# Layer 0's experts of chunk c + 2 spread over the whole of chunk c, between the parts of the chain to the next recurrence

## The chip, the cores and the metric

One core of a Trainium2 chip runs the whole program in one launch. The metric is the device time of the launch in microseconds (us). The kernel before was run three times: 1500.32, 1512.78 and 1517.42 us, median 1512.78. The page and the trace come from one further, profiled execution of the same program.

TensorE (PE) does the matrix products, VectorE (DVE) and GpSimd (POOL) the elementwise work, ScalarE (ACT) the activations and the loads of the experts' weights, SyncE (SP) issues the other transfers. Each engine works through its own list of instructions in order; semaphores join the lists.

## The reference

A decoder of two layers, float32, batch B = 4, T = 512 tokens of D = 128 numbers each. The change touches two pieces:

- **Layer 0's feed-forward (8 experts, 512 hidden numbers each).** x is normalised; a router of 9 columns (8 experts and a skip) gives a softmax; the two largest are kept as gates; x += gate_skip * normalised x, and for each expert x += gate_e * (gelu(xn @ w1[e]) @ w2[e]). All 8 experts are computed for all tokens.
- **Layer 1's first attention, a recurrence over tokens.** From the normalised x and its shift by one token come seven mixes, each multiplied by a 128 x 128 weight (r, w, k, v, a, b, gate). a and b are normalised per head. A state of 8 x 8 per head and sequence (16 heads, 4 sequences) is decayed by w, corrected by (state . a) b, added to by v k, and read by r. Its output is normalised per head, gated, multiplied by W_o and added to x.

After these come layer 1's cross attention and its experts, which are not touched.

## The kernel before, in words

The tokens are cut into NT = 4 chunks of 128 positions; a chunk holds these positions of all four sequences, so a tile is 128 x 512. Attention of layer 0 runs first (until about 615 us). Then comes one block in which, for chunk c, three things are done for different chunks at once. The order of each engine's list is written out by hand (the functions under `@block.tensor`, L2190, `@block.vector`, L2292, `@block.scalar`, L2497 and `@block.gpsimd`, L2566).

1. **The recurrence of chunk c**, on DVE: `dve_steps(dve, c, t0, t1)` (L1117) does 4 tokens in four dependent instructions (L1135, L1138, L1141, L1145), 32 such steps per chunk. A step needs `terms` from POOL (`pool_inputs`, L1113) for its block of 16 tokens. After each block POOL multiplies out the outputs (`pool_products`, L1161 to L1176), and DVE sums them in the middle of the next block (`dve_outputs`, L1188, after tokens 12, 28, 44, 60, 76, 92, 108 and 124 of a chunk). A figure such as `dve_steps(dve, c, 92, 96)` is a range of tokens in the chunk.
2. **The chain to the sequences of chunk c + 1**: norm of x (DVE statistics, POOL for 1/sqrt in `pool_norm`, DVE again), `pe_rec_turn` (transposes), `act_rec_turn`, `pool_rec_before`, seven mixes on DVE (`dve_rec_mix`, L924) each followed by a product on PE (L902), activations (`act_rec`, L947 to L965), sums of squares on PE (L906), `dve_rec_norms`, a square root on ACT, `dve_rec_inverse`, a spread on PE (L912), `dve_rec_units`; then three folds j = 2, 3, 4 which combine tokens in groups of four (`pool_fold`, `pe_fold`, `dve_fold`, `act_fold`); then SP writes the results to memory and loads them back in the layout of the recurrence (`sp_rec`). The first step of chunk c + 1 waits for that load.
3. **Layer 0's experts**: for each expert e of a chunk PE does `pe_up0` (L775, four pieces of 128 x 512, of which the third waits for the gelu of the first), ACT four gelus (`act_gelu0`, L868), PE `pe_down0` (L785, 16 small products), DVE `dve_add0` (L844, four adds). Before them stands the router (`pe_route0` in two parts, `dve_route0_logits`, `act_route0`, `dve_route0`, `dve_skip0`). Two banks hold down's results, so down of expert e waits for the add of e - 2. `act_gelu0` of an expert also issues the load of the weights two experts on.

Chunk c + 1 must have all 8 experts added before the chain to its sequences can begin. In the kernel before, during chunk c: the adds of experts 4 to 7 of chunk c + 1 stand after tokens 8, 16, 24 and 32, the mixes at token 52, the folds at tokens 76, 84 and 92, the router of chunk c + 2 beside the folds, and the adds of experts 0 to 3 of chunk c + 2 at tokens 104, 112, 120 and 128. PE does the experts in one stretch, after the last fold and until the norm of chunk c + 1. From chunk 1 on, the recurrence's output of chunk c - 1 is normalised and projected in the same loop (`pe_out1` with its parts mean, var, spread and wo, L1213 to L1232; `dve_out1_...`; `act_out1`). In chunk 2, which has no chunk c + 2, the context of the cross attention is prepared instead (`pe_ctx1`, L1310 to L1318, `dve_ctx1`, `act_ctx1`).

## Time and profile before

| | us |
|---|---|
| median of three runs (lowest, highest) | 1512.78 (1500.32, 1517.42) |
| the profiled execution | 1510.49 |
| its span | 1508.7 |
| PE busy in the span | 1267.3 (84%) |
| DVE busy | 958.9 (64%) |
| ACT busy | 651.5 (43%) |
| POOL busy | 425.8 (28%) |
| mean granted clock of PE | 0.833 |
| first and last step of the recurrence end (starts of L1145) | 770.6 and 1316.5 |

The span is the time from the first to the last instruction in the profile; the execution's own time is 1.8 us longer. Busy shares are means over stages with different limits: in the attention of layer 0 (until about 615 us) PE leads, in the stage of the recurrence DVE. The granted clock is 1.0 at 2.4 GHz and 0.5 at 1.2 GHz.

### The profile page before, as it was taken

The page shows a single profiled execution, that of the slowest core. Times are in us where ns is not written, and L with a number is a line of the kernel's source. Part 1 is how long each engine was busy: PE and PEld are TensorE (multiplying, and loading weights), DVE is VectorE, ACT ScalarE, POOL GpSimd, SP SyncE. Part 2 cuts the span into 40 slices and gives each one's busy share as a digit, 9 for nine tenths or more (in the row PEclk, how much of TensorE's full clock was granted, in tenths as well). Part 3 has the DMA queues.
Part 4 walks back from the last instruction along what each step waited for, and adds up shares of the span by engine and source line. Part 5 has one row for each costly group of instructions (what it writes and reads, how often), then busy time and mean ns, then how long its engine had stood idle before and what let it go on. Part 6 is the DMA issues. An engine that isn't in the chain of part 4 may idle for free.

```text
span 1508.7 us, 24116 instructions
## 1 busy us (share of the span) xinstructions
PE 1267.3 (84%) x8732; PEld 714.5 (47%) x8732; DVE 958.9 (64%) x2471; ACT 651.5 (43%) x1330; POOL 425.8 (28%) x711
## 2 busy tenths in 40 slices
PE   4999999999999999798954796696736798768877
PEld 2344444444444443575642474365416686645421
DVE  6566666666665660214269789788865777746665
ACT  0355565565665655234212332141214444625655
POOL 2132332000000000100436644744563212312434
PEclk8799999999999999699977896698755656665865
DMA  3000000000000001121430440161032200020111
GB/s 103 16 3 16 17 19 2 17 2 18 2 17 2 2 2 57 46 70 49 107 72 7 108 126 7 36 156 50 7 81 39 70 1 8 1 78 1 65 64 70
DMA packets 55893, 60.86 MB, mean 40 GB/s; under 512 B 6448, under 2 KB 41296, under 8 KB 54592
## 3 DMA queue, kind: packets, MB, share of 16 engines
q1 hardware_dynamic: 47464, 44.24, 11.3%
q10 hardware_dynamic: 8312, 15.09, 3.4%
q8 instruction: 70, 1.15, 0.3%
q14 instruction: 47, 0.39, 0.1%
HBM read 45.22 MB, written 8.26 MB: 35 GB/s over the span
## 4 chain that ended last, share of the span: by engine, by line
PE 31%; DVE 11%; POOL 6%; issue 5%; ACT 5%; SPq 1%; DMA 1%; ACTq 0%; POOLq 0%; DVEq 0%
PE st_bank L785 6%; PE st_bank L775 3%; PE pv_bank L775 3%; ACT p L1562 2%; PE st_bank L1458 2%; PE st_bank L1439 1%; DVE terms L1141 1%; DVE terms L1135 1%; DVE hist L1145 1%; PE mix_bank L1458 1%; PE st_bank L1787 1%; PE smax_bank L902 1%; POOL xi L1044 1%; PE st_bank L1472 1%; DVE sums L1138 1%
## 5 line engine op out<-in xcount | busy, mean ns | idle before, releaser
L643 ACT ACTIVATE probs<-st_bank 128x512 f32<-128x512 f32 (+3 forms) x576 | 271.8, 524 | 205.9 <-PE st_bank L470 204.6
L470 PE MATMUL st_bank<-q_t,k_t 32*128 32x512 f32 (+4 forms) x1152 | 306.9, 569 | 0.3 <-ACT probs L643 0.2
L450 PE MATMUL smax_bank<-k_t,q_t 32*128 32x512 f32 (+3 forms) x490 | 178.8, 568 | 6.3 <-DMA k_t<-qk_f 5.6
L494 PE MATMUL pv_bank<-probs,v_aug 128*32 128x256 f32 (+5 forms) x2048 | 155.9, 377 | 2.4 <-ACT heads_T L655 1.8
L470 PEld LDWEIGHTS st_bank<-q_t,k_t 32*128 32x128 f32 (+1 forms) x1152 | 104.8, 179 | 97.8 <-ACT probs L643 47.8
L450 PE MATMUL mix_bank<-k_t,q_t 32*128 32x512 f32 (+3 forms) x270 | 140.2, 600 | 0.2 <-DVE turn_a L567 0.2
L785 PEld LDWEIGHTS st_bank<-down,hidden 128*128 128x128 f32 x1024 | 123.3, 198 | 23.6 <-DVE x_sb L844 11.7
L450 PE MATMUL st_bank<-k_t,q_t 32*128 32x512 f32 (+3 forms) x264 | 133.9, 588 | 0.0
L785 PE MATMUL st_bank<-down,hidden 128*128 128x128 f32 x1024 | 123.6, 281 | 10.6 <-DVE x_sb L844 10.6
L668 POOL TENSOR_SCALAR sdev<-meanvar 128x4 f32<-128x4 f32 x24 | 7.3, 305 | 384.0 <-DVE meanvar L545 384.0
L585 DVE TENSOR_REDUCE mx<-smax_bank 128x1 f32<-128x512 f32 x127 | 84.1, 685 | 40.1 <-PE smax_bank L450 20.7
L494 PEld LDWEIGHTS pv_bank<-probs,v_aug 128*32 128x32 f32 (+1 forms) x2048 | 40.9, 108 | 143.8 <-ACT probs L643 63.4
L693 POOL TENSOR_SCALAR_AFFINE_SELECT probs<-probs 128x256 f32<-128x256 f32 x128 | 52.6, 411 | 151.6 <-ACT probs L643 151.6
L868 ACT ACTIVATE hidden<-st_bank 128x512 f32<-128x512 f32 x64 | 38.2, 597 | 114.5 <-PE st_bank L775 114.4
L1145 DVE TENSOR_REDUCE hist<-terms 128x32 f32<-128x288 f32 x128 | 83.1, 649 | 4.4
L1161 POOL TENSOR_TENSOR o_prod<-hist,seqs 128x96 f32<-128x96 f32 x31 | 14.0, 452 | 252.7 <-DVE hist L1145 252.7
L844 DVE SCALAR_TENSOR_TENSOR x_sb<-st_bank,gates,x_sb 128x128 f32<-128x128 f32 x128 | 35.9, 343 | 72.6 <-PE st_bank L785 72.6
L775 PE MATMUL st_bank<-x_T,up 128*128 128x512 f32 x128 | 75.0, 670 | 6.1 <-ACT hidden L868 6.0
L775 PE MATMUL pv_bank<-x_T,up 128*128 128x512 f32 x128 | 69.6, 627 | 0.0
L1141 DVE TENSOR_TENSOR terms<-sums,seqs 128x128 f32<-128x128 f32 x128 | 65.6, 512 | 4.4
L1562 ACT ACTIVATE p<-p,neg 128x77 f32<-128x77 f32 x192 | 49.1, 346 | 44.3 <-DVE neg L1524 44.3
L582 DVE CUSTOM_DVE_ANT_0 junk<-smax_bank,later 128x128 bf16<-128x128 f32 (+3 forms) x118 | 50.6, 451 | 25.6 <-PE mix_bank L450 12.8
(386 smaller groups left out, 2701.4 us busy)
## 6 DMA issues: line engine op xcount, KB each, us to landing
w_all<-scr_w SPq DMA_DIRECT2D x8, 1024.0 KB, 6.1
up<-in_up ACTq DMA_DIRECT2D x28, 256.0 KB, 2.9
down<-in_down ACTq DMA_DIRECT2D x28, 256.0 KB, 3.2
seqs<-scr_seq SPq DMA_DIRECT2D x24, 256.0 KB, 7.2
scr_seq<-dense SPq DMA_DIRECT2D x16, 256.0 KB, 2.4
seq_aw<-scr_aw SPq DMA_DIRECT2D x8, 320.0 KB, 9.1
q_t<-qk_f SPq DMA_DIRECT2D x32, 64.0 KB, 2.1
scr_aw<-sq SPq DMA_DIRECT2D x4, 320.0 KB, 3.0
```

The source lines that it names most:

```text
L450: m = pe.matmul(to[:, 0:w], q_t[at, g, qt * P:(qt + 1) * P], k_t[at, g, 0:w], start=True, stop=True)
L470: pe.matmul(score_banks[u % 3][0:kn, 0:T - q0], k_t[at, g, k0:k0 + kn], q_t[at, g, q0:T], start=True, stop=True).then_inc(a.st, 1)
L494: m = pe.matmul(pv_bank[32 * j:32 * j + 32, q0 + at:q0 + at + w], v_aug[0:kn, kt, 4 * g + j, :], probs[0:kn, (2 * v + j // 2) % NPR, j % 2 ...
L582: dve.tensor_tensor_reduce(junk[:, (2 * p + k) % 4, 0:w], src[:, 0:w], later[:, T - w:T], 1.0, -3e38, ALU.add, ALU.max, mx[:, G % 2, qt, j ...
L585: dve.tensor_reduce(mx[:, G % 2, qt, j:j + 1], src, AX.X, ALU.max).then_inc(a.mx_done, 1)
L643: act.activation(probs[0:kn, q % NPR, k, 0:T - q0], score_banks[u % 3][0:kn, 0:T - q0], ACT.Exp).then_inc(a.ex, 1)
L693: pool.affine_select(tri, tri, [[0, 2], [1, P]], ALU.is_ge, zero, base=0, channel_multiplier=-1).then_inc(a.cut, 1)
L775: pe.matmul(up_bank[k % 2], up0[:, g % WS, n * P:(n + 1) * P], x0_T[:, :], start=True, stop=True).then_inc(f.up, 1)
L785: m = pe.matmul(y_bank[g % 2][:, b * P:(b + 1) * P], hidden[:, g % 2, n, b * P:(b + 1) * P], down0[:, g % WS, n, :], start=(n == 0), stop= ...
L1141: dve.tensor_tensor(terms[:, buf, q, Q + 1:2 * Q + 1, :, :], sums[:, buf, q, :, :].unsqueeze(3).to_broadcast(wide), seq_of(blk, B_)[:, :, ...
L1145: dve.tensor_reduce(hist[:, buf, q, :, :], terms[:, buf, q, Q:3 * Q + 1, :, :].rearrange("p x i k -> p i k x"), AX.X, ALU.add).then_inc(r. ...
L1562: act.activation(p1[:, b % 2, h, :], p1[:, b % 2, h, :], ACT.Exp, bias=neg1[:, b % 2, h:h + 1]).then_inc(z.ex, 1)
```

## The change

The experts of chunk c + 2 begin at the start of chunk c. During chunk c stand now, on DVE, the adds of experts 6 and 7 of chunk c + 1 (after tokens 8 and 16) and those of experts 0 to 5 of chunk c + 2 (after tokens 28, 36, 52, 60, 72 and 84), with chunk c + 2's norm after token 4, its logits after token 12 and its gates after token 16. The norm of chunk c + 1 stands after token 24, its mixes after tokens 40 and 44, its folds after tokens 68, 80 and 88. PE's work of the chain, one function before, is three now (`pe_rec_proj`, `pe_rec_sums`, `pe_rec_spread`), and one down and one up of an expert stand between each two parts. On ACT the square root of the chain is a function of its own (`act_rec_root`), with gelus before and after it. On POOL the norm of chunk c + 2 moves to the first block of chunk c, the norm of chunk c + 1 and `pool_rec_before` to the second, fold 2 to the fourth, folds 3 and 4 to the fifth. Experts 4 and 5 of chunk 1 are added before the first step of chunk 0. In chunk 2 there is no chunk c + 2, and `pe_ctx1` stands between wo and the seven products. The order of the norms follows (`NORMS`), and so do two waits. In the lists of the engines the lines taken out are left out here.

```diff
-        NORMS = "f0 f1 r0 r1 f2 r2 f3 r3 z0 z1 z2 m0 z3 m1 m2 m3".split()
+        NORMS = "f0 f1 r0 f2 r1 f3 r2 r3 z0 z1 z2 m0 z3 m1 m2 m3".split()
...
-                    pe.wait_ge(r.unit, per(c - 1, 2, 1))
+                    pe.wait_ge(r.unit, per(c - 2, 2, 2))
...
         def pe_rec_turn(pe, c):
-            pe.wait_ge(f.shift, max(2, c + 1))
+            pe.wait_ge(f.shift, min(c + 2, NT))
...
-        def pe_rec(pe, c):
+        def pe_rec_proj(pe, c):
             for n in range(7):
...
+        def pe_rec_sums(pe, c):
             for k in range(2):
                 pe.wait_ge(r.sq, per(c, 2, k + 1))
                 for b in range(B):
                     m = pe.matmul(mix[:, 0:P], pick_row(4 * k + b), sq[:, k, b * P:(b + 1) * P], start=(k + b == 0), stop=(k + b == B))
             m.then_inc(r.n2, 1)
+
+        def pe_rec_spread(pe, c):
             pe.wait_ge(r.inv, c + 1)
             pe.wait_ge(r.kept, per(c, 5, 5))
...
+        def act_rec_root(act, c):
             act.wait_ge(r.n2f, c + 1)
             act.activation(nrm_sd[:, :], nrm[:, :], ACT.Sqrt).then_inc(r.n2s, 1)
...
+            pe_rec_proj(pe, 0)
+            pe_rec_sums(pe, 0)
+            pe_rec_spread(pe, 0)
+            for e in range(1, 6):
+                if e < 4:
+                    pe_fold(pe, 0, e + 1)
                 pe_down0(pe, 1, e)
                 pe_up0(pe, 1, e + 2)
+            for c in range(NT - 1):
+                before, second = c > 0, c + 2 < NT
+                if second:
+                    pe_route0(pe, c + 2, 0)
+                pe_down0(pe, c + 1, 6)
+                if second:
+                    pe_route0(pe, c + 2, 1)
+                    pe_up0(pe, c + 2, 0)
+                pe_down0(pe, c + 1, 7)
+                if second:
                     pe_up0(pe, c + 2, 1)
+                if before:
+                    pe_out1(pe, c - 1, "mean")
+                if second:
+                    pe_down0(pe, c + 2, 0)
+                if before:
+                    pe_out1(pe, c - 1, "var")
+                if second:
+                    pe_up0(pe, c + 2, 2)
+                pe_rec_turn(pe, c + 1)
+                if before:
+                    pe_out1(pe, c - 1, "spread")
+                if second:
+                    pe_down0(pe, c + 2, 1)
+                if before:
+                    pe_out1(pe, c - 1, "wo")
+                if second:
+                    pe_up0(pe, c + 2, 3)
+                else:
+                    pe_ctx1(pe)
+                pe_rec_proj(pe, c + 1)
+                if second:
+                    pe_down0(pe, c + 2, 2)
+                    pe_up0(pe, c + 2, 4)
+                pe_rec_sums(pe, c + 1)
+                if second:
+                    pe_down0(pe, c + 2, 3)
+                    pe_up0(pe, c + 2, 5)
+                pe_rec_spread(pe, c + 1)
+                pe_fold(pe, c + 1, 2)
+                if second:
+                    pe_down0(pe, c + 2, 4)
+                    pe_up0(pe, c + 2, 6)
+                pe_fold(pe, c + 1, 3)
+                if second:
+                    pe_down0(pe, c + 2, 5)
+                    pe_up0(pe, c + 2, 7)
+                pe_fold(pe, c + 1, 4)
...
+            for e in range(1, 6):
+                if e < 4:
+                    dve_fold(dve, 0, e + 1)
                 dve_add0(dve, 1, e)
             for c in range(NT - 1):
                 before, second = c > 0, c + 2 < NT
+                if second:
+                    dve_norm_stats(dve, c + 2, f, chunk(c + 2))
+                dve_steps(dve, c, 0, 4)
+                if second:
+                    dve_norm0(dve, c + 2)
+                dve_steps(dve, c, 4, 8)
                 dve_add0(dve, c + 1, 6)
+                dve_steps(dve, c, 8, 12)
+                if second:
+                    dve_route0_logits(dve, c + 2)
+                dve_steps(dve, c, 12, 16)
                 dve_add0(dve, c + 1, 7)
                 dve.wait_ge(f.acc, per(c + 2, E0 * B, 0))
                 dve_norm_stats(dve, c + 1, r, chunk(c + 1))
+                if second:
+                    dve_route0(dve, c + 2)
+                dve_steps(dve, c, 16, 20)
+                if second:
+                    dve_skip0(dve, c + 2)
+                dve_steps(dve, c, 20, 24)
+                dve_norm_apply(dve, c + 1, r, chunk(c + 1))
+                if before:
+                    dve_out1_center(dve, c - 1)
+                dve_steps(dve, c, 24, 28)
+                if second:
+                    dve_add0(dve, c + 2, 0)
+                dve_steps(dve, c, 28, 32)
+                if before:
+                    dve_out1_inverse(dve, c - 1)
                 dve_steps(dve, c, 32, 36)
                 if before:
+                    dve_out1_norm(dve, c - 1)
+                if second:
+                    dve_add0(dve, c + 2, 1)
                 dve_steps(dve, c, 36, 40)
+                dve_rec_mix(dve, c + 1, range(4))
+                dve_steps(dve, c, 40, 44)
                 if before:
                     dve_out1_residual(dve, c - 1)
+                dve_rec_mix(dve, c + 1, range(4, 7))
+                dve_steps(dve, c, 44, 48)
+                if not second:
+                    dve_norm_stats(dve, 0, z, chunk(0))
+                    dve_ctx1(dve)
                 dve_steps(dve, c, 48, 52)
+                if second:
+                    dve_add0(dve, c + 2, 2)
+                dve_rec_norms(dve, c + 1)
                 dve_steps(dve, c, 52, 56)
+                dve_rec_inverse(dve, c + 1)
                 dve_steps(dve, c, 56, 60)
+                if second:
+                    dve_add0(dve, c + 2, 3)
                 else:
                     dve_norm_apply(dve, 0, z, chunk(0))
                 dve_rec_units(dve, c + 1)
+                dve_steps(dve, c, 60, 68)
                 dve_fold(dve, c + 1, 2)
+                dve_steps(dve, c, 68, 72)
+                if second:
+                    dve_add0(dve, c + 2, 4)
+                dve_steps(dve, c, 72, 80)
                 dve_fold(dve, c + 1, 3)
+                dve_steps(dve, c, 80, 84)
+                if second:
+                    dve_add0(dve, c + 2, 5)
+                dve_steps(dve, c, 84, 88)
                 dve_fold(dve, c + 1, 4)
                 if second:
...
+            act_rec_root(act, 0)
+            for e in range(3, E0):
+                if e < 6:
+                    act_fold(act, 0, e - 1)
                 act_gelu0(act, 1, e)
+            for c in range(NT - 1):
+                before, second = c > 0, c + 2 < NT
+                if second:
+                    act_route0(act, c + 2, 0)
+                    act_route0(act, c + 2, 1)
+                    act_gelu0(act, c + 2, 0)
+                    act_gelu0(act, c + 2, 1)
+                if before:
                     act_out1(act, c - 1, "square")
+                if second:
+                    act_gelu0(act, c + 2, 2)
+                if before:
                     act_out1(act, c - 1, "root")
+                act_rec_turn(act, c + 1)
+                if second:
+                    act_gelu0(act, c + 2, 3)
+                else:
+                    act_ctx1(act, 0)
+                act_rec(act, c + 1)
+                if second:
+                    act_gelu0(act, c + 2, 4)
+                act_rec_root(act, c + 1)
+                if second:
+                    act_gelu0(act, c + 2, 5)
+                act_fold(act, c + 1, 2)
+                if second:
+                    act_gelu0(act, c + 2, 6)
+                act_fold(act, c + 1, 3)
+                if second:
+                    act_gelu0(act, c + 2, 7)
+                act_fold(act, c + 1, 4)
...
+                if k == 0 and c + 2 < NT:
+                    pool_norm(pool, c + 2, f)
+                if k == 1 and c + 1 < NT:
                     pool_norm(pool, c + 1, r)
                     pool_rec_before(pool, c + 1)
+                if c == 2 and k == 2:
+                    pool_clear1(pool)
+                if c == 2 and k == 3:
+                    pool_norm(pool, 0, z)
+                if k == 3 and c + 1 < NT:
+                    pool_fold(pool, c + 1, 2)
                 if k == 4 and c + 1 < NT:
                     pool_fold(pool, c + 1, 3)
                     pool_fold(pool, c + 1, 4)
                 if c == 3 and k == 3:
                     pool_norm(pool, 2, z)
+                if c == 2 and k == 6:
                     pool_norm(pool, 1, z)
             pool_products(pool, NT * NB - 1)
             pool_norm(pool, 0, m1)
```

## Rows read from the trace of the kernel before

**Rows 1.** Busy time by stretch (us, busy and instructions of each engine, granted clock, DMA share, GB/s): the loops of chunks 0, 1, 2.
```profile
768.20:885.00 116.80, 73.94 (x321) 48.20 (x322) 102.18 (x240) 27.22 (x43) 68.79 (x117) 0.79 0.25 60
885.00:1013.50 128.50, 100.18 (x442) 65.89 (x440) 108.66 (x249) 36.65 (x58) 67.58 (x120) 0.80 0.29 71
1013.50:1114.00 100.50, 64.65 (x271) 42.02 (x270) 80.60 (x170) 19.02 (x31) 60.88 (x98) 0.73 0.09 27
```

**Rows 2.** Waits of DVE, 768 to 1114 us (in total, times, longest).
```profile
DVE terms L1135 <- POOL terms L1113: 21.6, 1, 21.6
DVE x_sb L844 <- PE st_bank L785: 10.7, 9, 1.9
DVE esum L807 <- ACT expd L856: 8.7, 2, 4.5
DVE xi L924 <- PE smax_bank L902: 6.9, 3, 5.6
DVE lmax L800 <- PE mix_bank L763: 6.8, 2, 4.3
DVE xi L1079 <- PE smax_bank L1062: 5.0, 1, 5.0
```

**Rows 3.** DVE's groups, 768 to 1114 us (busy us, mean ns of one).
```profile
L1145 DVE TENSOR_REDUCE hist<-terms 128x32 f32<-128x288 f32 x87 | 56.6, 651 | 3.0
L1141 DVE TENSOR_TENSOR terms<-sums,seqs 128x128 f32<-128x128 f32 x87 | 49.3, 567 | 3.0
L1135 DVE TENSOR_TENSOR terms<-hist,seq_aw 128x160 f32<-128x160 f32 x87 | 47.6, 548 | 1.3
L1138 DVE TENSOR_REDUCE sums<-terms 128x16 f32<-128x128 f32 x87 | 24.9, 286 | 3.0
L1188 DVE TENSOR_REDUCE o_seq<-o_prod 128x64 f32<-128x896 f32 x21 | 22.6, 1078 | 0.3 <-POOL o_prod L1176 0.3
L844 DVE SCALAR_TENSOR_TENSOR x_sb<-st_bank,gates,x_sb 128x128 f32<-128x128 f32 x80 | 22.4, 343 | 10.7 <-PE st_bank L785 10.7
```

**Rows 4.** The chain to the next sequences: SP's first write, the last loads' stretch.
```profile
849.60 0.37 SPq L981 DMA_DIRECT2D scr_seq<-dense  x1
...
876.00:877.00 1.00, 1.00 (x9) 0.82 (x8) 0.78 (x3) 0.00 (x0) 1.00 (x1) 1.00 0.11 37
```

**Rows 5.** PE's timeline: down after a pause; down, up, down; sums.
```profile
774.18 6.13 PE L785 MATMUL st_bank<-down,hidden 128*128 128x128 f32 x27 [10.60 <-DVE x_sb L844]
...
858.84 3.73 PE L785 MATMUL st_bank<-down,hidden 128*128 128x128 f32 x32
...
865.95 3.73 PE L785 MATMUL st_bank<-down,hidden 128*128 128x128 f32 x32
...
941.84 1.95 PE L906 MATMUL mix_bank<-sq,pick_in 128*128 128x128 f32 x16
```

**Rows 6.** ACT's timeline: table load, gelu; the issue of one of an expert's two loads.
```profile
853.46 1.28 ACT L868 ACT_TABLE_LOAD   x1
854.75 0.60 ACT L868 ACTIVATE hidden<-st_bank 128x512 f32<-128x512 f32 x1
...
862.98 0.45 ACTq L747 DMA_DIRECT2D down<-in_down  x1
```

**Rows 7.** POOL's timeline: products of a block, inputs of the next but one, 1/sqrt.
```profile
882.65 0.44 POOL L1161 TENSOR_TENSOR o_prod<-hist,seqs 128x96 f32<-128x96 f32 x1 [5.30 <-DVE hist L1145]
...
886.68 1.46 POOL L1113 TENSOR_TENSOR terms<-seq_v,seqs 128x512 f32<-128x512 f32 x1
...
918.39 1.04 POOL L670 TENSOR_TENSOR rstd<-sdev,neg_half 128x4 f32<-128x4 f32 x1
```

**Rows 8.** PE's timeline in chunk 2: wo, turn (the context follows it), products.
```profile
1053.45 0.79 PE L1231 MATMUL st_bank<-bo1a,one_row 1*128 1x128 f32 x2 [5.83 <-DVE o_n L1251]
...
1059.10 1.06 PE L725 MATMUL mix_bank<-ident,xn 128*128 128x128 f32 x4
...
1068.50 2.79 PE L902 MATMUL smax_bank<-xi,w1a 128*128 128x512 f32 x4
```

More of the change, by code:

```diff
@@ L2597, in _ @@
                     pool_norm(pool, 2, z)
-                if c == 2 and k == 3:
-                    pool_norm(pool, 0, z)
-                if c == 2 and k == 7:
+                if c == 2 and k == 6:
                     pool_norm(pool, 1, z)
```

120 lines of the change are left out of this document (10 added, 110 removed).

## The prediction, made before the changed kernel was run

> **What bounds the kernel now.** I read the page's busy shares first and then cut the span into stretches, since no engine leads in all of them. In the three loops of the recurrence [rows 1] DVE is busy 102.18 of 116.8, 108.66 of 128.5 and 80.60 of 100.5 us, with POOL at about 60% and PE under 80%: DVE's list leads, and what it waits for is the only time to be had. The rest of the kernel hangs on this list at one point: the cross attention needs the last fold of chunk 3's chain, which ends at 1114 us, where the third stretch ends. So I price the list from 768 to 1114 us, 346 us.
>
> The waits of DVE come next [rows 2]. The largest, 21.6 us, is the first load of the sequences, ahead of the first step. The others: 10.7 us in nine waits for `down`, 8.7 and 6.8 us for the router's exponential and logits (two chunks), 6.9 us for the seven products, of which 5.6 in chunk 2 behind the context, and 5.0 us for chunk 2's last fold. A step of 4 tokens costs 0.651 + 0.567 + 0.548 + 0.286 = 2.05 us, with the gaps 2.1; the sum over outputs 1.1; an expert's adds overlap and take 1.1 [rows 3].
>
> On PE a down and an up take 7.1 us, of which the down is 3.6 and the up 3.5 [rows 5] (7.11 from one start to the next, 858.84 and 865.95). DVE spends 2 x 2.1 + 1.1 = 5.3 us per expert in the stretch of experts, so PE sets the pace there and idles elsewhere. After a pause it runs slower: 27 products took 6.13 us where 32 took 3.73.
>
> **What goes.** The ends of the sum are given after each term.
> 1. The adds of experts 4 and 5 of chunk 1 move into the wait of 21.6 us: 2 x 1.1 = 2.2 us. PE has already done both downs there. They are covered by the load, which nothing of this chunk delays. In chunk 2 one step now stands behind the last fold and not before it: 2.1 us. Together 4.3.
> 2. The nine waits for down: 10.7 us.
> 3. The waits of the router: 8.7 + 6.8 = 15.5 us.
> 4. The two waits of chunk 2 for products and fold: 5.6 + 5.0 = 10.6 us.
> Sum 41.1 us. The number of adds, steps and router operations on DVE is otherwise the same.
>
> **What comes.** PE, ACT and POOL take their lists in order, and each piece of expert put between two parts of the chain is a piece that the chain waits for, unless DVE has as much to do.
> 1. *Norm of chunk 3 at the start of chunk 1.* POOL stands before it with the products of the last block (4.0 us, from 882.65 to 886.68), the inputs of the next (1.46) and the norm (about 1.5 with its 1.04) [rows 7]: 7.0 us. DVE has the statistics (1.2) and a step: 3.6 us of wait, once. In chunk 0 there are no products: 0.
> 2. *Expert 6 of chunk c + 1.* Its down stands behind the router's transposes, which wait for the norm. PE comes from a pause: between 3.6 us and the 6.1 of the slow row [rows 5], plus 0.3, less a step: 1.8 to 4.3. I take the middle, 3.0; twice 6.0.
> 3. *Expert 7 of chunk c + 1.* Its down stands behind up of expert 0 of chunk c + 2, whose third piece needs a gelu; on ACT this gelu stands behind the exponential, which waits for DVE's logits. From the logits on: exponential 0.3, issue of two weight loads 0.85, table load 1.28, gelu 0.60 [rows 6], two pieces of up 1.8, down 3.6, hand-overs 0.2: 8.6 us. DVE has one step: 6.5 us of wait, twice 13.0 (5.3 to 10 each). And the statistics for the chain to the next sequences stand behind this add.
> 4. *The norms (`dve_rec_norms`).* From the last mix: product 1.1, down 3.6, up 3.5 with 1.3 more for the table load of gelu, sums 1.95 [rows 5]: 11.4 us. DVE has two steps and an add, 5.3: 6.0 us, twice 12.0 (4.5 to 6.5 each).
> 5. *The units.* After the sums: down 3.6, up 4.8, half of the spread 1.1 = 9.5; DVE has 0.3 + 2.1 + 0.9 + 3.2 (a step with an output) + 1.1 = 7.5: 2.0, twice 4.0 (0 to 2.5 each).
> 6. *Folds.* Between folds 3 and 4 PE has 1.3 + 7.1 + 1.6 = 10 us, DVE about 8.5: 1.5, twice 3.0 (0 to 3 each).
> 7. *Output of chunk 0, in chunk 1.* The inverse waits for a gelu and a table load, about 1.4; the add of expert 1 of chunk 3 for a down that stands behind the spread, 1.7. The fourth mix waits for wo (5.65, from 1053.45 to 1059.10 [rows 8], at most half of it faster), up 4.8 and a product 1.1, beside DVE's 1.1 + 1.7 + 2.1 + 2.1 = 7.0: 4.6 down to 1.8, middle 3.2. Sum 6.3.
> 8. *The load of the next sequences.* From SP's first write at 849.60 to the last landing just after 876 [rows 4] are 26.5 us; the router's and the adds' work that covered it beside nine steps is gone from there. With 1.5 for the inputs and 0.3 before it I have 28.3, or about 27 since fewer loads of weights run beside. DVE has 10 steps, 3 outputs and the statistics of the norm, 21 + 3.2 + 1.2 = 25.4: 1.5, twice 3.0 (0 to 3 each).
> 9. *Chunk 2.* From the gate on: wo 5.65, then the context, 1068.50 - 1059.10 - 0.85 for the transposes = 8.55 [rows 8], a product 1.3, hand-overs 0.3 = 15.8. DVE has a step and three mixes, 4.2: 11.6, and 1.2 for fold and norm. 12.8 (10 to 14).
> Sum: 3.6 + 6.0 + 13.0 + 12.0 + 4.0 + 3.0 + 6.3 + 3.0 + 12.8 = 63.7 us. Waits of 0.3 to 0.8 us that stood at these places before and are now inside the new ones: 3.8 us off, 59.9.
>
> Net + 59.9 - 41.1 = + 18.8 us at the last fold. Behind it the load of chunk 3 and of the queries goes through SP as before, so it arrives at the end in full. 1510.49 + 18.8 = 1529.3 us. The profiled execution is 2.3 us under the median of the runs (1512.78) and inside their spread; I add nothing for that.
>
> A place where row and page differ is the table load, of which chunks 0 and 1 get more, since gelus now stand between sigmoids, roots and exponentials. The row shows 1.28 us, and the gelu behind it starts at 854.75, at once [rows 6]. The Trainium skill (ScalarE: Activation LUTs, What ACT_TABLE_LOAD costs) puts a drain of about 1.38 us on top of the 1.28 for each switch. By that page, an estimate, the three table loads in terms 3 to 5 would cost some 8 us more over two chunks, and the result would be 1537; the trace does not show the drain.
>
> **The rivals.**
> *A. The gaps are filled as the list intends; not slower.* Where POOL works beside DVE, single instructions of the step take longer, and DVE then has more to do between two parts of the chain than PE. If that covers terms 2, 4, 5, 6, 7 and 8, there remain 3.6 + 13.0 + 12.8 = 29.4: 1510.5 - 41.1 + 29.4 = 1499. It decides at the norms: a step would have to take 5 us and not 2.1 for two of them and an add to cover PE's 11.4. Against it is the mean of 2.05; for it, that part of these terms is small. Chance 0.17, of which 0.10 reach more than 1% faster.
> *B. PE keeps its full clock.* The granted clock is 0.79, 0.80 and 0.73 in the three stretches [rows 1], with pauses in all. With the experts spread, chunks 0 and 1 have few pauses. Term 2 falls to 1.8 each (- 2.4), term 3 to 5.8 each (- 1.4), term 7 to 4.9 (- 1.4), term 6 to nothing (- 3): 1521. Chance 0.15. The Trainium skill (TensorE: Matmul & The Clock Gate, HAM oscillation) says that bursts of products with pauses between them keep falling back to the half clock and advises to keep the engine fed; by that rule case B is the likelier one, with the same rows and the same 1521. I hold against it that the pauses at the start of each chunk stay, since PE has nothing between the last fold and the norm.
> *C. The slow clock and a busier transfer.* Terms 2, 3, 6 and 8 at their upper ends: + 2.6 + 7 + 3 + 3 = + 15.6, less some overlap: 1543. Chance 0.17.
> *D. The end does not hang on the last fold.* DVE could take the shift out of its own pauses in the cross attention, and the time stays at 1511. The scores of the first chunk wait for the queries' transfer, which SP issues behind chunk 3's load, so I give it 0.06.
> The forecast's own case, 1529, gets 0.45, its own range 1520 to 1538.
>
> **How the numbers follow.** One per cent (15 us) is about what a measurement can tell here from no change: above 1528 or under 1498. Slower by over 1%: C's 0.17 and two thirds of 0.45, together 0.47. Within 1%: a third of the forecast's, B, D and 0.07 of A, 0.43. Faster: 0.10. The range goes from 1502, near A, to 1546, just above C.
>
> **What would show it.** On DVE, new waits of about 6 us before the add of expert 7 (line of `dve_add0`, after token 16) and before the norms, twice each; one of over 10 us at the fourth mix in chunk 2; 3 to 4 us at the norm of chunk 3; the waits for logits and exponential gone. Loops of chunks 0 and 1 of about 129 and 144 us instead of 116.8 and 128.5, and a third stretch of about 92 instead of 100.5 up to the last fold. The first step at 768 as before. It is wrong if the last fold of chunk 3 ends before 1120 us, and its mechanism is wrong if DVE waits less than 3 us at the norms or at expert 7.

## The result: 1542 us, 2.2% slower

The changed kernel takes 1541.99 us (median of four runs, 1538.78 to 1548.94) against 1511.84 us for the kernel before on the same chip. The ratio is 1.0216, with a 95% interval from 1.0146 to 1.0285. The forecast was 1529, the range 1502 to 1546: the direction and the place were right, the size too small. In the table of the experiments below, four runs that stood in a slower state of the chip (three of the kernel before, one of the last kernel) are left out of the medians. The profiled execution took 1541.17 us. Its page begins (engine, busy us, share of the span, instructions):

```profile
span 1539.4 us, 24111 instructions
...
PE 1263.3 (82%) x8724; PEld 716.2 (47%) x8732; DVE 960.8 (62%) x2471; ACT 654.8 (43%) x1333; POOL 424.0 (28%) x711
```

Every engine has as much to do as before, within 4 us. So the loss is waiting, and the stretches say where. These are the windows of the three loops, in the columns of [rows 1]: us, busy and instructions of PE, PE's weight loads, DVE, ACT and POOL, granted clock, DMA share, GB/s.

```profile
778.50:907.10 128.60, 83.91 (x406) 55.62 (x406) 102.17 (x240) 35.36 (x55) 64.96 (x114) 0.86 0.28 67
907.10:1055.50 148.40, 102.44 (x504) 72.09 (x504) 106.78 (x242) 38.81 (x59) 67.48 (x120) 0.85 0.23 55
1055.50:1150.60 95.10, 44.07 (x122) 25.64 (x123) 76.49 (x155) 12.42 (x19) 58.72 (x91) 0.57 0.08 23
```

I subtract DVE's busy time from each stretch to get its idle time. Before, from [rows 1], it is 14.6, 19.8 and 19.9 us, together 54.3. Now it is 26.4, 41.6 and 18.6, together 86.6. DVE idles 32.3 us more and is busy 6.0 us less, which gives +26.3 us from the first step to the last fold: 345.9 us before, 372.2 after (372.1 by the rounded windows).

The waits of DVE in the loops are now (what waits, for what: us in total, times, longest):

```profile
DVE x_sb L844 <- PE st_bank L785: 27.8, 7, 8.7
DVE xi L928 <- PE smax_bank L902: 16.5, 5, 11.8
DVE nrm L934 <- PE mix_bank L908: 10.8, 2, 5.4
DVE terms L1141 <- POOL terms L1119: 7.0, 1, 7.0
DVE dense L945 <- PE mix_bank L916: 5.4, 2, 2.7
DVE o_inv L1248 <- ACT o_sd L1272: 4.0, 1, 4.0
DVE xn L793 <- POOL rstd L670: 3.5, 1, 3.5
```

The router's waits of [rows 2], 8.7 and 6.8 us, are gone; chunk 2's wait for its last fold (5.0 us at L1079) is 1.2 at L1085. The first load's wait fell from 21.6 to 7.0 us; it ends where the first loop begins and is not in the 86.6. In their place stand waits for PE at most parts of the chain: at the adds, the products, the norms, the spread. PE is not full: it idles 44.7, 46.0 and 51.0 us in the three stretches. It idles at the wrong times. The clearest case is right behind the last fold. This is PE's timeline at the start of chunk 1 (start, us, instruction, in brackets the idle time before it and what ended it):

```profile
913.47 1.16 PE L757 MATMUL mix_bank<-ident,xn 128*128 128x128 f32 x4 [31.14 <-DVE xn L793]
914.42 4.77 PE L785 MATMUL st_bank<-down,hidden 128*128 128x128 f32 x32
...
922.52 1.02 PE L775 MATMUL pv_bank<-x_T,up 128*128 128x512 f32 x2
926.55 1.85 PE L775 MATMUL st_bank<-x_T,up 128*128 128x512 f32 x2 [3.01 <-ACT hidden L868]
928.19 1.91 PE L775 MATMUL pv_bank<-x_T,up 128*128 128x512 f32 x2
```

For 31 us PE has nothing: the next item in its list, the router's transposes for chunk 3, needs the norm that begins with chunk 1. In the kernel before, the experts stood in just this hole. All eight experts now share the rest of the loop with the chain.

### The profile page after: what moved, and what is told of

The parts are those of the page before. It is cut to its first block, busy times and chain, and to the rows that moved or that the text cites. A ratio compares the mean times of both kernels' runs of the same rounds, so it can differ in the third digit from the quotient of the medians.

```text
span 1539.4 us, 24111 instructions
## 1 busy us (share of the span) xinstructions
PE 1263.3 (82%) x8724; PEld 716.2 (47%) x8732; DVE 960.8 (62%) x2471; ACT 654.8 (43%) x1333; POOL 424.0 (28%) x711
## 3 DMA queue, kind: packets, MB, share of 16 engines
q1 hardware_dynamic: 47464, 44.24, 11.3%
## 4 chain that ended last, share of the span: by engine, by line
PE 27%; DVE 14%; POOL 7%; ACT 5%; issue 3%; DMA 2%; SPq 2%; ACTq 0%; another core or an unknown queue 0%; POOLq 0%; DVEq 0%
PE st_bank L785 5%; PE st_bank L775 2%; PE pv_bank L775 2%; DVE hist L1151 2%; DVE terms L1141 2%; DVE terms L1147 2%; PE st_bank L1445 2%; PE st_bank L1464 1%; ACT p L1568 1%; DVE o_seq L1194 1%; DVE sums L1144 1%; PE mix_bank L1464 1%; PE smax_bank L902 1%; PE st_bank L1793 1%; POOL xi L1050 1%
## 5 line engine op out<-in xcount | busy, mean ns | idle before, releaser
L470 PE MATMUL st_bank<-q_t,k_t 32*128 32x512 f32 (+4 forms) x1152 | 310.1, 575 | 0.2 <-ACT probs L643 0.2
L785 PEld LDWEIGHTS st_bank<-down,hidden 128*128 128x128 f32 x1024 | 130.3, 207 | 11.3 <-issue 10.8
L785 PE MATMUL st_bank<-down,hidden 128*128 128x128 f32 x1024 | 130.1, 290 | 0.0
L494 PEld LDWEIGHTS pv_bank<-probs,v_aug 128*32 128x32 f32 (+1 forms) x2048 | 41.1, 108 | 146.1 <-ACT probs L643 63.4
L775 PE MATMUL st_bank<-x_T,up 128*128 128x512 f32 x128 | 73.1, 655 | 11.3 <-ACT hidden L868 11.3
L1141 DVE TENSOR_TENSOR terms<-hist,seq_aw 128x160 f32<-128x160 f32 x127 | 70.2, 552 | 2.6
```

Of the source, the lines that this page charges most:

```text
L470: pe.matmul(score_banks[u % 3][0:kn, 0:T - q0], k_t[at, g, k0:k0 + kn], q_t[at, g, q0:T], start=True, stop=True).then_inc(a.st, 1)
L494: m = pe.matmul(pv_bank[32 * j:32 * j + 32, q0 + at:q0 + at + w], v_aug[0:kn, kt, 4 * g + j, :], probs[0:kn, (2 * v + j // 2) % NPR, j % 2 ...
L775: pe.matmul(up_bank[k % 2], up0[:, g % WS, n * P:(n + 1) * P], x0_T[:, :], start=True, stop=True).then_inc(f.up, 1)
L785: m = pe.matmul(y_bank[g % 2][:, b * P:(b + 1) * P], hidden[:, g % 2, n, b * P:(b + 1) * P], down0[:, g % WS, n, :], start=(n == 0), stop= ...
L1141: dve.tensor_tensor(terms[:, buf, q, 0:Q + 1, :, :], prev.unsqueeze(1).to_broadcast(wide), by.unsqueeze(2).to_broadcast(wide), ALU.mult).t ...
```

## The experiments

All figures below are read the same way. "Loops" is the time from the first step of the recurrence to the last fold of chunk 3, split at the first steps of chunks 1 and 2. Each kernel is compared with runs of the kernel before on its own chip.

| kernel | loops (sum), us | median, us | before there | ratio (95%) |
|---|---|---|---|---|
| before, again | 116.5 128.5 100.6 (345.5) | 1513.38 | 1512.02 | 1.0005 (0.9969 to 1.0042) |
| after, again | 128.5 148.9 95.4 (372.9) | 1543.51 | 1512.56 | 1.0223 (1.0177 to 1.0270) |
| down 7 first | 124.4 140.2 94.2 (358.8) | 1529.76 | 1512.02 | 1.0102 (1.0065 to 1.0139) |
| downs 6, 7 first | 120.3 135.1 94.5 (349.8) | 1514.87 | 1512.56 | 1.0023 (0.9991 to 1.0054) |
| context early | 128.5 148.6 92.6 (369.7) | 1538.86 | 1512.56 | 1.0186 (1.0137 to 1.0235) |
| sums early | 128.7 148.0 95.4 (372.1) | 1537.54 | 1512.02 | 1.0167 (1.0127 to 1.0207) |
| norm first | 128.1 144.9 95.5 (368.5) | 1544.72, a single run | 1514.19 | none |
| three together | 118.6 133.3 93.8 (345.7) | 1510.72 | 1512.56 | 1.0001 (0.9965 to 1.0036) |
| and chain first | 111.2 127.2 93.1 (331.5) | 1501.99 | 1512.02 | 0.9937 (0.9900 to 0.9973) |
| chain first alone | 121.7 140.0 95.5 (357.2) | 1523.52 | 1514.19 | 1.0067 (1.0022 to 1.0112) |
| and context late | 112.1 127.3 84.4 (323.8) | 1485.06 | 1514.19 | 0.9813 (0.9744 to 0.9882) |

### Both kernels again

No edit: how well do the loops repeat?

> The kernel before, unchanged, as one more profile of it. The first step of the recurrence started at 768.2 us in its one profile so far, and at 773.7 to 783.3 us in five profiles of the changed kernel and of experiments with the same list up to there. Theory 'lists': this start scatters by some 10 us for the kernel before as well, from the attention's granted clock; it should lie between 768 and 784 here, and the three loops should take 345.9 us again within 1 us. Rival 'start' (the change delays it): 768 to 770 again.

> The changed kernel, unchanged, timed again beside the kernel before. In the first pair of profiles the first step of the recurrence started at 768.2 us before and at 778.5 us after, though all code up to there but two adds is the same. Theory 'lists' (the time is lost in the loops of chunks 0 to 2, where PE, ACT and POOL work through their lists in order): the start varies between executions, and from the first step to chunk 3's last fold it takes 372 us again (345.9 before). Rival 'start' (the change itself delays the first load, by the downs and ups of experts 4 and 5 beside it): the first step starts at 776 us or later again, and some 10 us of the difference are real and of that origin.

The loops of before repeat within 0.4 us (345.9, 345.5) and those of after within 0.7 us (372.2, 372.9), as the theory said. On the start it was the rival 'start' that named both values: 768.3 us before, 783.2 after. In all, the first step stands at 768.2 and 768.3 us in the two profiles of before, and at 769.6 to 783.9 in the eleven whose lists are the changed ones, among them 769.6 and 770.7. Most of that offset is older than the change. The first norm behind layer 0's attention starts at 614.55 and 615.57 us in the two of before, at 619.71 and 625.20 in the two of after, with a granted clock of 1.00 and 0.99 against 0.95 between 300 and 500 us. And up to POOL's third norm, the first of the chain to chunk 0's sequences, the lists of both kernels are the same. It stands here, before and after:

```profile
693.01 1.25 POOL L670 TENSOR_TENSOR rstd<-sdev,neg_half 128x4 f32<-128x4 f32 x1
700.96 1.25 POOL L670 TENSOR_TENSOR rstd<-sdev,neg_half 128x4 f32<-128x4 f32 x1
```

From it to the first step are 75.2 and 75.3 us in the two profiles of before, and 75.0 to 77.8 in the eleven (77.6 and 76.8 in the two of after). So of the 10.4 us between the first two profiles 8.0 are there before the lists differ, and 2.4 come behind that point. I read the loops for the cause, and the medians only for the sum.

### The downs of experts 6 and 7 ahead of the router and of expert 0

Expert 7's down only:

```diff
                     pe_route0(pe, c + 2, 1)
-                    pe_up0(pe, c + 2, 0)
                 pe_down0(pe, c + 1, 7)
                 if second:
+                    pe_up0(pe, c + 2, 0)
                     pe_up0(pe, c + 2, 1)
```

> Changed kernel, with only the down of expert 7 of chunk c + 1 moved, from behind up of chunk c + 2's expert 0 to ahead of it; it still stands behind the router's products. Theory 'lists': the wait for it (6.8 and 8.7 us) falls to about 1 us each, the waits for expert 6 (4.3 and 3.5) stay; 12 to 15 us faster than the changed kernel, about 1529, that is half of what both downs bring. Rival 'router' (it is the router's parts that stand in the way, not the up and its gelu): under 5 us.

Both downs:

```diff
-                if second:
-                    pe_route0(pe, c + 2, 0)
                 pe_down0(pe, c + 1, 6)
-                if second:
-                    pe_route0(pe, c + 2, 1)
-                    pe_up0(pe, c + 2, 0)
                 pe_down0(pe, c + 1, 7)
                 if second:
+                    pe_route0(pe, c + 2, 0)
+                    pe_route0(pe, c + 2, 1)
+                    pe_up0(pe, c + 2, 0)
                     pe_up0(pe, c + 2, 1)
```

> Changed kernel, with PE's downs of experts 6 and 7 of chunk c + 1 ahead of the router of chunk c + 2. Only PE's order differs. Theory 'lists': DVE's waits before the adds of expert 6 (4.3 and 3.5 us) and expert 7 (6.8 and 8.7 us) go, 23 us in all; a few come back as a wait for the router's logits or exponential; 15 to 23 us faster than the changed kernel, about 1522. Rival 'shared port' (what costs is that DVE's steps run beside POOL's, not the waits): the waits go, but the steps take longer, and less than 5 us are won.

With both ahead the loops lose 23.1 us against the repeat of after (22.4 against the first) and the median falls from 1543.5 to 1514.9. Of the 26.3 us that the change adds to the loops, 22.4, or 85%, hang on two positions in PE's list. Down 7 alone gives 13.4, more than half of it. The waits of DVE in the loops of the second kernel:

```profile
DVE xi L928 <- PE smax_bank L902: 16.2, 5, 11.8
DVE nrm L934 <- PE mix_bank L908: 10.8, 2, 5.4
...
DVE x_sb L844 <- PE st_bank L785: 3.9, 3, 2.2
```

The adds' 27.8 us became 3.9. Of the other lines only that of the output's inverse moved, from 4.0 to 2.2. The rival, that DVE is slowed by a port it shares with POOL while it has the same waits, falls: it had no reason to answer to PE's order.

### The norm of chunk 3 ahead of POOL's products

```diff
+                if k == 0 and c + 2 < NT:
+                    pool_norm(pool, c + 2, f)
                 if blk:
                     pool_products(pool, blk - 1)
                 if blk + 1 < NT * NB:
                     pool_inputs(pool, blk + 1)
-                if k == 0 and c + 2 < NT:
-                    pool_norm(pool, c + 2, f)
```

> Changed kernel, with only POOL's norm of chunk c + 2 ahead of the products of the last block. Theory 'lists': DVE's wait for it in chunk 1 (3.5 us) goes, the loop of chunk 1 takes 145 us and not 148.4, the others stay. Rival: PE is the later one at this place, the wait moves to the add of expert 6, and the loop stays at 148 us.

Chunk 1's loop is 144.9 us instead of 148.4 or 148.9, and no other loop moved beyond 0.5 us. The next waits there, on DVE's timeline, are unchanged:

```profile
920.76 1.13 DVE L844 SCALAR_TENSOR_TENSOR x_sb<-st_bank,gates,x_sb 128x128 f32<-128x128 f32 x4 [3.43 <-PE st_bank L785]
935.35 1.13 DVE L844 SCALAR_TENSOR_TENSOR x_sb<-st_bank,gates,x_sb 128x128 f32<-128x128 f32 x4 [8.64 <-PE st_bank L785]
```

They start from the norm, and the norm moved as a whole.

### The sums of squares ahead of expert 2

```diff
                 pe_rec_proj(pe, c + 1)
+                pe_rec_sums(pe, c + 1)
                 if second:
                     pe_down0(pe, c + 2, 2)
                     pe_up0(pe, c + 2, 4)
-                pe_rec_sums(pe, c + 1)
-                if second:
                     pe_down0(pe, c + 2, 3)
                     pe_up0(pe, c + 2, 5)
                 pe_rec_spread(pe, c + 1)
```

> Changed kernel, with the sums of squares on PE right behind the seven products, and both pairs of down and up behind them, ahead of the spread. The same work stands between products and spread. Theory 'lists': the wait before the norms (5.4 us, twice) goes, but DVE waits more for expert 2's down and for the spread, since PE has as much to do up to there as before: within 4 us of the changed kernel. Rival 'order' (each wait has its own cause and price, and a term taken away is won): 8 to 11 us faster.

Nothing gained: 372.1 us against 372.2. The wait at the norms had been 5.4 us, twice. DVE's timeline in chunk 0 now shows it in two other places:

```profile
829.72 1.13 DVE L844 SCALAR_TENSOR_TENSOR x_sb<-st_bank,gates,x_sb 128x128 f32<-128x128 f32 x4 [2.80 <-PE st_bank L785]
836.72 0.95 DVE L938 RECIPROCAL nrm<-nrm_sd 128x128 f32<-128x128 f32 x1 [3.92 <-ACT nrm_sd L971]
```

2.80 us at expert 2's add (1.03 before the edit), and 3.92 at the inverse (none before), since ACT's root still stood behind the gelu of expert 4. I had expected the second wait at the spread; the rival 'order' falls. Two things hold here at once: one engine's list was changed and the other two kept the old order, and between the products and the spread as much work stood as before. This kernel does not separate them.

### The context ahead of the output's spread

```diff
                 pe_rec_turn(pe, c + 1)
+                if not second:
+                    pe_ctx1(pe)
                 if before:
                     pe_out1(pe, c - 1, "spread")
...
                     pe_up0(pe, c + 2, 3)
-                else:
-                    pe_ctx1(pe)
                 pe_rec_proj(pe, c + 1)
```

> Changed kernel, with the context of the cross attention on PE right behind the turn of chunk 3 and ahead of the spread and of wo, where PE waits for DVE anyway. Theory 'lists': the wait of 11.8 us before the fourth mix in chunk 2 falls to about 3 us, 8 us faster than the changed kernel. Rival: the weights for it have not arrived that early (their load starts when the last expert is added), PE stands still for them, and the wait for the inverse or the norm takes the place of the one removed: within 3 us of the changed kernel.

Chunk 2's loop fell from 95.3 us to 92.6 only. DVE's timeline:

```profile
1093.60 0.69 DVE L1253 TENSOR_TENSOR o_n<-o_cen,smax_bank 128x512 f32<-128x512 f32 x1 [6.40 <-PE smax_bank L1230]
1103.87 0.75 DVE L928 SCALAR_TENSOR_TENSOR xi<-xx,mix,xs 128x512 f32<-128x512 f32 x1 [3.93 <-PE smax_bank L902]
```

The wait of 11.84 us at the fourth mix is 3.93, but 6.40 us stand at the output's spread, which had none. The context was put in front of another thing that DVE needs. The rival had the time right (2.5 us over all loops, not 8), but not for the weights: PE goes through the context here with no wait longer than 0.52 us, for ACT.

### Together, and the chain's parts next to each other

The downs, the norm and the context in one kernel:

> Changed kernel with three edits: the downs of experts 6 and 7 ahead of the router, the context ahead of the spread in chunk 2, and on POOL the norm of chunk c + 2 ahead of the products of the last block. Theory 'lists': the gains add, 23 + 8 + 3.5 less about 5 of waits that come back, so 25 to 34 us faster than the changed kernel: 1508 to 1517, about as the kernel before. Rival 'chain' (the waits are one chain; taking some of them only moves its lateness to the next wait): under 15 us.

From 372.2 the three should take off 22.4, 3.5 and 2.7, to 343.6; measured are 345.7, so the gains add within 2 us and the rival 'chain' falls. 1510.72 us is no difference from before. The next kernel adds this to it: each of experts 2 to 5 stands one part of the chain later, on all three engines. PE's part of it:

```diff
                 pe_rec_proj(pe, c + 1)
+                pe_rec_sums(pe, c + 1)
                 if second:
                     pe_down0(pe, c + 2, 2)
                     pe_up0(pe, c + 2, 4)
-                pe_rec_sums(pe, c + 1)
-                if second:
-                    pe_down0(pe, c + 2, 3)
-                    pe_up0(pe, c + 2, 5)
                 pe_rec_spread(pe, c + 1)
                 pe_fold(pe, c + 1, 2)
                 if second:
-                    pe_down0(pe, c + 2, 4)
-                    pe_up0(pe, c + 2, 6)
+                    pe_down0(pe, c + 2, 3)
+                    pe_up0(pe, c + 2, 5)
...
                 pe_fold(pe, c + 1, 4)
+                if second:
+                    pe_down0(pe, c + 2, 5)
+                    pe_up0(pe, c + 2, 7)
```

On ACT the root and the folds come ahead of gelus 4 to 7; on DVE the adds of experts 2 to 5 stand after tokens 60, 72, 84 and 96.

> The three edits of x6_all, and one pair of down and up fewer between the products and the spread: the adds and pairs of experts 2 to 5 of chunk c + 2 each move one place back, the last pair behind the last fold, where PE stands still for 25 us. Theory 'lists': the waits before the norms (5.4 us, twice) and the spread (2.7 us, twice) go but for 1 to 2 us, the loops together take 333 us after 345.7, and the kernel takes 1498, about 1% less than the kernel before. Rival 'load' (the time after the last fold is the load of the next sequences, and DVE's cover is used up there): the waits come back at the first step of chunks 1 and 2, 1506 or more.

The same edit on the changed kernel alone, without the other three:

> Changed kernel, with only the edit that x7_chain has more than x6_all: one pair of down and up fewer between products and spread, the last pair behind the last fold. Theory 'lists': 14 us faster than the changed kernel as x7_chain's loops are than x6_all's (345.7 and 331.5), loops 358, time 1528; the waits are worth the same wherever the others stand. Rival 'chain' (the waits depend on each other, and lateness taken here returns at the next chunk's experts 6 and 7): under 7 us.

In the kernel with all edits DVE has no wait at the first steps of chunks 1 and 2, so the rival 'load' falls. The edit takes off 14.2 us in the first setting (345.7 to 331.5) and 15.0 in the second (372.2 to 357.2). The waits at the norms, 10.8 us before it, are 0.5 in all in the first and none in the second; those at the spread go from 5.4 to 3.9 and 2.8. This is what the sums alone could not do. The gain has two sources that these kernels do not separate: the shorter links between the chain's parts, and one expert that now runs behind fold 4, in PE's hole of 31 us.

### The context behind fold 2

The last kernel is the one with all of this, and the context between folds 2 and 3 of chunk 2 (in the lists of PE, ACT and DVE) instead of next to the transposes:

```diff
                 pe_rec_turn(pe, c + 1)
-                if not second:
-                    pe_ctx1(pe)
...
                 pe_fold(pe, c + 1, 2)
                 if second:
                     pe_down0(pe, c + 2, 3)
                     pe_up0(pe, c + 2, 5)
+                else:
+                    pe_ctx1(pe)
```

> As x7_chain, but in chunk 2 the context of the cross attention stands on PE and ACT behind fold 2, where PE has no experts, and on DVE ahead of fold 3. Theory 'lists': of DVE's waits in chunk 2 that x7_chain still has (6.4 us at the norm of the output, 3.9 at the fourth mix) about 9 us go, and 2 to 3 us come at fold 3; about 6 us faster than x7_chain, 1496, about 1% less than the kernel before. Rival 'queries' (what hangs on the context is the cross attention itself): the scores start later behind the last fold, and nothing is won.

Chunk 2's loop is 84.4 us (93.1 in the kernel that it builds on), with 1485.06 us in the median: 1.9% faster than before, by an interval of 1.2 to 2.6%. Of the two waits that I named, the 6.4 us at the output's norm are gone, but 3.3 of the 3.9 at the fourth mix are left; none stands at fold 3, and the 1.3 us at chunk 2's last fold went too. The first scores are masked 26.2 us behind the last fold, 26.6 in the kernel that it builds on, so the rival 'queries' falls. Its three windows, in the columns of [rows 1]:

```profile
774.30:886.50 112.20, 86.12 (x430) 56.58 (x428) 104.78 (x241) 33.97 (x54) 64.42 (x111) 0.90 0.32 77
886.50:1013.80 127.30, 97.78 (x440) 65.42 (x440) 107.47 (x241) 37.63 (x58) 68.62 (x122) 0.85 0.26 63
1013.80:1098.20 84.40, 45.66 (x122) 26.04 (x123) 76.44 (x156) 12.42 (x19) 58.49 (x91) 0.58 0.09 27
```

DVE idles 7.4, 19.8 and 8.0 us here, 35.2 together, against 54.3 before and 86.6 with the change as made. Among the waits that are left (the second line is the first load, ahead of the loops):

```profile
DVE xi L928 <- PE smax_bank L902: 8.6, 5, 3.3
DVE terms L1141 <- POOL terms L1119: 5.8, 1, 5.8
DVE dense L945 <- PE mix_bank L916: 4.0, 2, 2.7
DVE o_inv L1248 <- ACT o_sd L1272: 3.8, 1, 3.8
```

So the idea of the change, experts over the whole chunk, pays once no expert stands in front of a part of the chain that DVE is about to need.

## Why the prediction was right in direction and too small in size

**What bounds it: right.** The end moved with the last fold of chunk 3, as taken. Over the kernels the loops and the medians go together: -22.1 us (against before) in the loops of the last kernel beside -29.1 in the median, +3.9 beside +2.3 with both downs first, +11.3 beside +9.3 with the chain first alone, +26.3 beside +30.2 with the change. The difference scatters by up to 7 us around nothing, less than the drifting start. Rival D, an end that does not hang on the fold, falls.

**What goes: 41.1 us were held, and the groups agree.** The waits for router, products and fold are gone as listed. The load's wait gave back more than term 1 had: besides the adds (8 fewer, 2.2 us) and the step (2.1), the statistics of chunk 2's norm moved ahead of the first step (4 x 0.3 us) and one output left the stretch (1.1). DVE's busy time fell by 6.0, where I had 4.3. A step costs more than before, by its groups in the three loops (busy us, mean ns of one), which answer to [rows 3]:

```profile
L1141 DVE TENSOR_TENSOR terms<-hist,seq_aw 128x160 f32<-128x160 f32 x86 | 51.6, 600 | 1.9
L1147 DVE TENSOR_TENSOR terms<-sums,seqs 128x128 f32<-128x128 f32 x86 | 49.4, 575 | 3.0
```

That is 2.11 us instead of 2.05, 5 us over 86 steps. The others paid it back: the two scalings of the output at L1255 took 1.1 us together, where before, at L1249, they took 4.6 for the same shape, and three groups of the norms and the skip (L793, L833, L551) took 2.2 us less. The 4.6 us are one scaling of 0.55 and one of 4.03, and the long one lies beside POOL's clearing of three tiles. Before, on DVE and on POOL:

```profile
1048.64 4.03 DVE L1249 TENSOR_SCALAR o_cen<-o_n,gn_w,gn_b 128x512 f32<-128x512 f32 x1
1048.85 1.80 POOL L1300 MEMSET q_s<- 128x2048 f32 x1
1050.59 1.80 POOL L1301 MEMSET v_aug<- 77x2048 f32 x1
```

The change moved the scaling away from the clearing. I had priced neither.

**What comes: 63.7 us were forecast, about 72 measured.** Term by term, from the idle times on DVE's timeline:

| term | forecast | measured |
|---|---|---|
| 1 norm of chunk 3 | 3.6 | 3.5 |
| 2 expert 6, twice | 6.0 | 4.3 + 3.5 = 7.8 |
| 3 expert 7, twice | 13.0 | 6.8 + 8.7 = 15.4 |
| 4 norms, twice | 12.0 | 5.4 + 5.4 = 10.8 |
| 5 units, twice | 4.0 | 2.7 + 2.7 = 5.4 |
| 6 folds and small adds | 3.0 | 3.4 |
| 7 output of chunk 0 | 6.3 | 4.0 + 2.3 + 4.2 = 10.5 |
| 8 load of the next sequences | 3.0 | 0 |
| 9 chunk 2 | 12.8 | 15.1 |

The rows of the large ones, on DVE's timeline of the changed kernel:

```profile
788.68 1.13 DVE L844 SCALAR_TENSOR_TENSOR x_sb<-st_bank,gates,x_sb 128x128 f32<-128x128 f32 x4 [4.29 <-PE st_bank L785]
800.38 1.12 DVE L844 SCALAR_TENSOR_TENSOR x_sb<-st_bank,gates,x_sb 128x128 f32<-128x128 f32 x4 [6.75 <-PE st_bank L785]
843.34 0.29 DVE L934 TENSOR_SCALAR nrm<-mix_bank 128x128 f32<-128x128 f32 x1 [5.40 <-PE mix_bank L908]
912.98 1.12 DVE L793 TENSOR_SCALAR xn<-x_sb,meanvar,rstd 128x128 f32<-128x128 f32 x4 [3.55 <-POOL rstd L670]
933.90 1.13 DVE L844 SCALAR_TENSOR_TENSOR x_sb<-st_bank,gates,x_sb 128x128 f32<-128x128 f32 x4 [8.66 <-PE st_bank L785]
955.79 0.95 DVE L1248 RECIPROCAL o_inv<-o_sd 128x128 f32<-128x128 f32 x1 [4.03 <-ACT o_sd L1272]
1100.51 0.75 DVE L928 SCALAR_TENSOR_TENSOR xi<-xx,mix,xs 128x512 f32<-128x512 f32 x1 [11.84 <-PE smax_bank L902]
```

Each wait that I named, except that of term 8, stands where I put it, and those that I called decisive (norms, expert 7) are above 3 us. Of the larger errors two have a row:

- *Term 3 in chunk 1*, 8.7 us against 6.5. I took 0.9 us for each of the two pieces of up in front of the down. In the rows of PE above they took 1.85 and 1.91, behind 3.01 us of waiting for the gelu. The windows of this stretch show the granted clock (ninth figure, behind POOL's) fall from 1.00 to 0.54 behind that wait:

```profile
920.00:926.50 6.50, 3.54 (x16) 2.12 (x15) 5.00 (x13) 2.12 (x4) 1.18 (x4) 1.00 0.29 79
926.50:930.00 3.50, 3.45 (x5) 1.41 (x6) 0.00 (x0) 1.08 (x2) 3.50 (x10) 0.54 0.47 153
```

  In chunk 0 the same two pieces took 1.12 and 1.02 us, with 1.79 us of waiting before them and 1.00 granted, and DVE's wait was 6.75 us and not 8.66. From the third piece to the start of the down are 1.82 us in chunk 0 (794.71 to 796.53) and 3.34 in chunk 1 (926.55 to 929.89). So 1.5 of the 1.9 us between the two chunks are these pieces at the half clock. ACT's rows for the gelu of chunk 1:

```profile
923.54 0.23 ACT L856 ACTIVATE expd<-shifted 128x36 f32<-128x36 f32 x1 [6.98 <-DVE shifted L802]
923.92 0.65 ACTq L747 DMA_DIRECT2D down<-in_down  x1
924.60 1.28 ACT L868 ACT_TABLE_LOAD   x1 [0.83 <-issue]
925.90 0.60 ACT L868 ACTIVATE hidden<-st_bank 128x512 f32<-128x512 f32 x1
```

  Exponential, issue, table load and gelu are as priced. The Trainium skill (ScalarE: Activation LUTs, What ACT_TABLE_LOAD costs) adds a drain of about 1.38 us to a load; here too none shows, 924.60 + 1.28 being 925.88 and the gelu starting at 925.90.
- *Term 7*, 10.5 against 6.3. For the inverse I had one gelu and a table load on ACT in front of the root, 1.4 us, and the wait was 4.03: ACT's list has the four gelus of expert 2 there (950.76 to 954.09), each behind a piece of PE's up, and then the table load.

Term 8 was nothing: DVE never waited at the first step of chunks 1 and 2. Term 9 was short by the small waits at the later products. I also took 3.8 us off for waits of before that the new ones would swallow; the balance leaves about 2.9 for them (72.0 - 36.8 - 32.3).

From one balance to the other: DVE's idle time rose by 32.3 us where I had 59.9 - 36.8 = 23.1, and its busy time fell by 6.0 where I had 4.3. That is 9.2 - 1.7 = 7.5 us, the distance from +18.8 to +26.3. The failing step is thus the sum of new waits, 63.7 us for 72, in terms 3 and 7 above all: in term 3 the two pieces of up were priced at the full clock, and in term 7 one gelu stood in front of the root where ACT's list has four.

**What would show it.** The loops came out as 128.6, 148.4 and 95.1 us where I had said 129, 144 and 92. The first step was not at 768 as said, but at 778.5, of which 8.0 us were there before the lists differ (above). Behind the last fold there was some time back: 394.5 us from there to the end before, 388.7 and 391.2 in the two profiles of after. The first scores are masked 28.0 us behind the fold before and 26.1 after; the rest of this difference has no cause shown. Between the two profiled executions, 1510.49 and 1541.17 us, the 30.7 us are thus 10.4 of a later start, 26.3 in the loops and 5.9 back behind the fold. Without the 5.9 us, which I had not forecast, the profiled execution would have taken 1547 us, outside the range; that the time lies inside it is in part luck.

**The rivals.** *A* put the norms at nothing; they cost 10.8 us. *B* had the clock right: granted were 0.86 and 0.85 in chunks 0 and 1, up from 0.79 and 0.80 [rows 1], with PE's work now spread. The Trainium skill (TensorE: Matmul & The Clock Gate, HAM oscillation) advises just this, to keep the engine fed, and the trace agrees for the clock of these two loops; over the whole span it is 0.833 before and 0.829 after. It did not help the time: terms 2 and 3, which B made 3.6 and 11.6, were 7.8 and 15.4. In chunk 1 the clock was at 0.54 during the very pieces that term 3 waits for (the window above), however high its mean over the loop. In chunk 2, where no experts are left, the clock fell to 0.57. *C* had the nearest number, 1543, by the upper ends of terms 2, 3, 6 and 8, and was right of term 3 in chunk 1, by the half clock, while the busier transfer of term 8 never came. That its number fits is luck: against the forecast's own case these four terms brought 1.8 + 2.4 + 0.4 - 3.0 = 1.6 us where C had 15.6.

## What stays open

Whether the up to 2.5 us more between POOL's third norm and the first step (75.0 to 77.8 us in eleven profiles against 75.2 and 75.3) belong to the change: two profiles of before don't say how far it scatters there. And how the 15 us of putting the chain first divide between its shorter links and the expert in PE's hole.

## What to carry to other kernels

When independent work is put between the parts of a dependent chain, compare at each place the piece put in with what the consumer of the next part still has to do: a product, an expert's down and up and the sums, 11.4 us by the forecast, against 5.3 us of DVE's work gave a wait of 5.4. Put such a piece behind the part that it stood in front of, in every list that holds the two. For the downs of experts 6 and 7 that was PE's list alone, and it gave 22.4 us; for the sums, whose root stood behind a gelu in ACT's list, PE's alone gave nothing. Use the hole in which the producer has nothing at all. A better mean clock says nothing of the time if the waits of the leading engine grow.

## What the runs showed of the hardware

- Where PE's work was spread over a loop with fewer pauses, its granted clock was higher: 0.79 and 0.86 in chunk 0's loop before and after (73.9 and 83.9 us busy), 0.90 in the last kernel's (86.1 us). Where the work was taken away it was lower: 0.73 and 0.57 in chunk 2's loop (64.7 and 44.1 us busy).
- ACT loads a table ahead of what its instruction waits for, so the load can hide in a wait: at 915.28 us it took 1.28, and the exponential behind it ran only at 923.54, with 6.98 us idle between them.
- The same scaling on DVE, 128x512 with the same operands, took 0.55 to 0.93 us elsewhere in the loops and up to 4.03 us beside POOL's MEMSETs. In the five profiles in which it began during them, it ended 0.28 us behind the end of the third: at 1052.67 and 1052.42 us in the two of before (4.03 and 4.02 us long), at 1095.49 with the context early (1.17 us), at 1063.77 with the three edits together (1.19) and at 1044.21 with the chain first (1.16). No kernel moved the MEMSETs alone. The Trainium skill (GPSIMD Engine Reference, Specifications) says that GpSimd shares its SBUF interfaces with VectorE; these rows fit that, and no run isolates it as the cause.
- Layer 0's attention is the same in all these kernels. Between 300 and 500 us it ran with a granted clock of 0.95 in six profiles and of 0.98 to 1.00 in the other seven; the first norm behind it started at 619.4 to 625.2 us in the six and at 614.4 to 619.9 in the seven.
